# Two normalised convolutions on eight cores: an earlier start for GpSimd's differences, a fifth output buffer, another queue for the last tile's store, and a last unit but one in two strips

### Which function is being tuned?

```python
def reference(x, L0_conv_w, L1_conv_weight, L1_conv_bias):
    # _gn: mean and variance over groups of 2 channels (4 groups), then (v - m) / sqrt(s + eps)
    # _L0_conv_ref: depthwise 13 x 13, reflect padding
    # _L1_conv_ref: 8 -> 8 channels, 3 x 3, edge padding, weights = sign(w) * mean(|w|), plus bias
    x = x + _L0_conv_ref(_gn(x), L0_conv_w)
    x = x + _L1_conv_ref(_gn(x), L1_conv_weight, L1_conv_bias)
    return x
```

### What was edited?

1. GpSimd: the in-place difference of tile 0 waits for the statistics of channel 0 alone to have read their data (a new semaphore, `channel_read`), and the in-place difference of tile 4 (the first of channel 1) waits for those of the group; before, tile 0 waited for the group.
2. A fifth output buffer, `spare_out`, in SBUF (8 KB a partition; the memory reserved for dynamic DMA is set to 2048 to make room); the sums of units 2, 3 and 4 wait for tiles 29, 30 and 31, and the sum of unit u waits for the store of unit u - 5.
3. The store of the last tile (31) is issued by SyncE, as soon as the tile is summed and ahead of the loads of unit 11 on; before, ScalarE issued it behind the two squares of that tile.
4. Unit 35 is multiplied, summed and stored one window at a time.

```diff
+NO = 5
-        yout = [both_weights[:, 0:2 * UC].bitcast(F32)]
+        yout = [both_weights[:, 0:2 * UC].bitcast(F32), sb("spare_out", [P, UC])[:]]
...
+        def stores_of(u):
+            return 2 if u in (0, UNITS - 2, UNITS - 1) else 1
         def unit_stored(u):
-            twice = (u % 4 == 0) + (u == UNITS - 1)
-            return stored[u % 4], 16 * (u // 4 + 1 + twice)
+            return stored[u % NO], 16 * sum(stores_of(v) for v in range(u % NO, u + 1, NO))
...
             sp.wait_ge(rows_ready, SUB * CHUNKS)
+            sp.dma_start(*tile_rows(CHUNKS - 1)).then_inc(y_stored[(CHUNKS - 1) % Y_TILES], 16)
             for u in range(EARLY_U + 3, UNITS):
                 load_unit(u)
...
                 mix(n, DOWN)
-                if n % GROUP_CHUNKS == 0:
+                if n == 0:
+                    pool.wait_ge(channel_read, 1)
+                elif n == TILES:
+                    pool.wait_ge(part_mean_ready, 1)
+                elif n % GROUP_CHUNKS == 0:
                     pool.wait_ge(part_mean_ready, n // GROUP_CHUNKS + 1)
                 mix(n, UP)
...
-                if u + 1 < UNITS:
+                if u + 2 < UNITS:
                     convolve(u, windows(u)).then_inc(u_conv_done, 1)
+                elif u + 1 < UNITS:
+                    for win in windows(u):
+                        convolve(u, (win,)).then_inc(u_conv_done, 1)
                 else:
                     for half in range(2):
                         convolve(u, windows(u), (half,)).then_inc(u_conv_done, 1)
...
             square_rows(CHUNKS - 1, 1)
             square_rows(CHUNKS - 1, 0)
-            store_tile(CHUNKS - 1)
...
+                elif u == UNITS - 2:
+                    for w in range(2):
+                        act.wait_ge(added[u % UN], u // UN + 1 + w)
+                        act.dma_start(y2[q + STEP * w:q + STEP * (w + 1), :, :].rearrange("r c e -> (r c) e"),
+                                     out[C:P - C, w * W:(w + 1) * W]).then_inc(stored[u % NO], 16)
...
+                    if g == 0 and unit == NBN - 1:
+                        last.then_inc(channel_read, 1)
...
-                if 1 <= u <= Y_TILES:
-                    dve.wait_ge(*tile_stored(CHUNKS - 1 - Y_TILES + u))
-                if u >= 4:
-                    dve.wait_ge(*unit_stored(u - 4))
-                if u + 1 < UNITS:
+                if NO - Y_TILES <= u < NO:
+                    dve.wait_ge(*tile_stored(CHUNKS - NO + u))
+                if u >= NO:
+                    dve.wait_ge(*unit_stored(u - NO))
+                if u + 2 < UNITS:
                     add_banks(u, 0, 4)
+                elif u + 1 < UNITS:
+                    add_banks(u, 0, 2)
+                    dve.wait_ge(u_conv_done, u + 2)
+                    add_banks(u, 2, 4)
                 else:
+                    dve.wait_ge(u_conv_done, u + 2)
                     add_banks(u, 0, 1)
-                    dve.wait_ge(u_conv_done, u + 2)
+                    dve.wait_ge(u_conv_done, u + 3)
                     add_banks(u, 1, 2)
...
-    nc = bacc.Bacc("TRN2", target_bir_lowering=False, num_devices=CORES)
+    nc = bacc.Bacc("TRN2", target_bir_lowering=False, num_devices=CORES, dynamic_dma_scratch_size=2048)
```

More of the change, by code:

```diff
@@ L180, in build @@
         average_ready, act_gate_ready = sem("average_ready"), sem("act_gate_ready")
+        channel_read = sem("channel_read")
         wmax_ready, dve_step = sem("wmax_ready"), sem("dve_step")
@@ L202, in build @@
         added = [sem(f"added{s}") for s in range(UN)]
-        stored = [sem(f"stored{s}") for s in range(4)]
+        stored = [sem(f"stored{s}") for s in range(NO)]
         def part_rows(t):
@@ L238, in piece_of, with tile_rows @@
             return piece_loaded[k % 3][n], 16 * (k // 3 + 1)
+        def tile_rows(n):
+            k, t = divmod(n, TILES)
+            s, q = n % Y_TILES, RB * A_T * t
+            tile = yst[:, s * SUB * PY:(s + 1) * SUB * PY]
+            rows = y1[k:k + 1, q:q + RB * A_T, :].rearrange("k (a r) w -> (k r) a w", r=RB)
+            rows = rows.rearrange("r a (c j) -> r c a j", c=CB)
+            rows = rows.rearrange("r c a j -> (r c) a j")
+            return rows, tile.rearrange("p (a j) -> p a j", a=A_T)
         def tile_stored(n):
@@ L402, in _ @@
             copy_shared_rows(UNITS - 1)
-            for s in range(4):
-                sp.wait_ge(*unit_stored(UNITS - 4 + (s - UNITS) % 4))
+            for u in range(UNITS - NO, UNITS):
+                sp.wait_ge(*unit_stored(u))
         @block.gpsimd
@@ L596, in store_tile @@
             def store_tile(n):
-                k, t = divmod(n, TILES)
-                s, q = n % Y_TILES, RB * A_T * t
-                tile = yst[:, s * SUB * PY:(s + 1) * SUB * PY]
                 act.wait_ge(rows_ready, SUB * (n + 1))
[L602 to L605, removed]
+                act.dma_start(*tile_rows(n)).then_inc(y_stored[n % Y_TILES], 16)
             def high_weights(k):
@@ L690, in store_unit @@
                 act.wait_ge(*unit_added(u))
-                out, q = yout[u % 4], 2 * STEP * u + 1
+                out, q = yout[u % NO], 2 * STEP * u + 1
                 if u == 0:
@@ L696, in store_unit @@
                                  out[C:P - C, W:]).then_inc(stored[0], 16)
+                elif u == UNITS - 2:
[3 more added lines that the diff above has]
+                                     out[C:P - C, w * W:(w + 1) * W]).then_inc(stored[u % NO], 16)
                 elif len(windows(u)) == 2:
                     act.dma_start(y2[q:q + 2 * STEP, :, :].rearrange("(w r) c e -> (r c) w e", w=2),
-                                 out[C:P - C, :].rearrange("p (w e) -> p w e", w=2)).then_inc(stored[u % 4], 16)
+                                 out[C:P - C, :].rearrange("p (w e) -> p w e", w=2)).then_inc(stored[u % NO], 16)
                 else:
@@ L704, in store_unit @@
                         act.dma_start(y2[q:H, :, cols].rearrange("r c e -> (r c) e"),
-                                     out[C:P, cols]).then_inc(stored[u % 4], 16)
+                                     out[C:P, cols]).then_inc(stored[u % NO], 16)
             act.wait_ge(vr_ready, 1)
@@ L914, in add_banks @@
                 nc.vector.scalar_tensor_tensor(
-                    out=yout[u % 4][:, cols], in0=acc[:, bank + b0:bank + b1, :].rearrange("p b e -> p (b e)"),
+                    out=yout[u % NO][:, cols], in0=acc[:, bank + b0:bank + b1, :].rearrange("p b e -> p (b e)"),
                     scalar=oscale[:], in1=yin[u % UN][:, cols], op0=ALU.mult, op1=ALU.add).then_inc(added[u % UN], 1)
```

### What does the profiler show before the change?

One profiled execution on the slowest core, in us unless ns is written; L12 is line 12 of the kernel. 1 busy time (PEld: TensorE's weight loads), 2 busy tenths in 40 slices (PEclk: granted clock), 3 DMA queues, 4 the chain that ended last, 5 costly groups with the idle time before them and its releaser, 6 DMA issues.

```text
span 601.2 us, 8076 instructions; the slowest of 8 cores (591.3 to 601.2 us)
## 1 busy us (share of the span) xinstructions
PE 529.5 (88%) x2914; PEld 238.9 (40%) x2914; DVE 505.7 (84%) x583; ACT 411.7 (68%) x453; POOL 130.9 (22%) x69
## 2 busy tenths in 40 slices
PE   0008899999999999999999999599799999999995
PEld 0003334434443434443434444245355555555552
DVE  3779999889999889999889975395788888887794
ACT  0027768686878678786878775397688888677860
POOL 1044334443434444244433420000000000000000
PEclk9999989999999999999999999889799999999998
DMA  8984899989889989785487999999899999999866
GB/s 224 323 264 127 243 327 260 285 230 265 255 242 249 283 238 284 207 232 155 110 203 183 250 283 248 255 284 323 302 326 343 342 334 342 326 322 337 292 228 206
DMA packets 112254, 158.32 MB, mean 263 GB/s; under 512 B 6495, under 2 KB 85215, under 8 KB 112215
## 3 DMA queue, kind: packets, MB, share of 16 engines
q1 hardware_dynamic: 37234, 90.70, 52.8%
q10 hardware_dynamic: 74981, 67.11, 36.6%
HBM read 74.82 MB, written 67.11 MB: 236 GB/s over the span
## 4 chain that ended last, share of the span: by engine, by line
PE 53%; DMA 29%; DVE 9%; SPq 5%; issue 2%; ACT 1%; DVEq 0%; ACTq 0%
PE acc L451 37%; DMA x<-y 11%; PE acc L467 10%; DMA y<-yst 6%; DMA sides<-y 6%; PE acc L532 4%; DMA x<-in_xb 3%; DVE halves L825 3%; SPq L279 2%; DVE xbn L746 2%; DMA sides<-sides 2%; SPq L335 2%; DMA sides<-halves 2%; DVE yst L838 1%; SPq L321 1%
## 5 line engine op out<-in xcount | busy, mean ns | idle before, releaser
L451 PE MATMUL acc<-halves,both_weights 128*128 128x512 f16 x1152 | 262.9, 384 | 9.6 <-DVE both_weights L818 7.2
L532 PE MATMUL acc<-x,sign 128*128 128x512 f16 x584 | 179.2, 389 | 8.7 <-DVE yst L914 4.5
L451 PEld LDWEIGHTS acc<-halves,both_weights 128*128 128x128 f16 x1152 | 109.2, 99 | 158.6 <-issue 28.4
L825 DVE SCALAR_TENSOR_TENSOR halves<-x,gain,halves 128x1040 f16<-128x1040 f32 x64 | 95.5, 1494 | 15.7 <-ACT halves L576 15.6
L419 POOL TENSOR_TENSOR mixed<-x 128x1040 f32<-128x1040 f32 x32 | 64.6, 2018 | 139.9 <-DVE halves L825 129.7
L897 DVE TENSOR_TENSOR x<-halves,x 128x2048 f16<-128x2048 f32 (+2 forms) x39 | 83.8, 2151 | 10.2 <-ACT x L664 10.1
L746 DVE BATCH_NORM_STATS2 xbn<-x 128x6 f32<-128x508 f32 (+1 forms) x128 | 79.1, 669 | 15.3 <-DMA x<-in_xb 15.0
L838 DVE SCALAR_TENSOR_TENSOR yst<-acc,unscale,halves_y 128x1024 f32<-128x1024 f32 x64 | 81.8, 1277 | 10.5 <-PE acc L469 7.4
L584 ACT ACTIVATE halves_y<-acc,level,unscale 128x1024 f32<-128x1024 f32 x32 | 38.5, 1204 | 67.5 <-PE acc L469 34.7
L593 ACT ACTIVATE square_buf<-yst,unlevel 128x1024 f16<-128x1024 f32 x64 | 72.7, 1136 | 16.6 <-DVE yst L838 16.6
L419 POOL TENSOR_TENSOR x<-x 128x1040 f32<-128x1040 f32 x32 | 66.0, 2062 | 81.3 <-DVE halves L825 56.6
(11 more groups left out here) (91 smaller groups left out, 401.9 us busy)
## 6 DMA issues: line engine op xcount, KB each, us to landing
y<-yst ACTq DMA_DIRECT2D x32, 1024.0 KB, 6.9
x<-in_xb SPq DMA_DIRECT2D x56, 520.0 KB, 6.2
y<-yst ACTq DMA_DIRECT2D x27, 896.0 KB, 10.4
x<-y SPq DMA_DIRECT2D x31, 448.0 KB
sides<-halves SPq DMA_DIRECT2D x96, 130.0 KB, 4.6
x<-y SPq DMA_DIRECT2D x18, 512.0 KB, 8.6
y<-both_weights ACTq DMA_DIRECT2D x8, 896.0 KB, 10.6
x<-in_xb SPq DMA_DIRECT2D x8, 585.0 KB, 6.6
```

Of the source, the lines that this page charges most:

```text
L451: mm = nc.tensor.matmul(sums(part)[:, a:a + 4, :], wt[k % 2][:, w:w + P], part_rows(src[r])[:, a:a + 4, j:j + J_OUT], start=starts and j = ...
L532: mm = nc.tensor.matmul(out, wt, src[:, c0 + tap - 1:c1 + tap - 1, 1:1 + J_OUT], start=first, stop=last)
L825: nc.vector.scalar_tensor_tensor(out=part_rows(lo[m % RING]), in0=part_source(n, part), scalar=gain[g % 2][:], in1=part_rows(hi[m % RING]) ...
```

### How fast was the old version?

| what | value |
|---|---|
| time, median of 3 runs | 608.62 us (604.97 to 608.83) |
| profiled execution, its own time | 602.97 us |
| span of its slowest core (core 2) | 601.2 us (all cores 591.3 to 601.2) |
| busy: TensorE / VectorE / ScalarE / GpSimd | 529.5 / 505.7 / 411.7 / 130.9 us |
| granted TensorE clock, core 2 | 0.980 |
| first product of stage one | 46.80 us |
| store of tile 31 (chain of waits) | from 384.75 us, for 37.47 us |
| GB/s in the slices of 15 us from 391 us on | 284 323 302 326 343 342 334 342 326 322 337 292 228 206 |
| HBM read / written | 74.82 / 67.11 MB |

### What did the forecast say?

It took the first stage as bound by TensorE once started, the second by TensorE and close to the transfers' limit. Start 1.5, turn 2.5 and end 0.7 sum to 4.7 us, giving 603.9 us, range 599.5 to 608.5.

### Did it help?

Change in run time: -0.36%.

| | before | after |
|---|---|---|
| median, same chips | 606.36 us (21 runs) | 604.39 us (21 runs) |
| ratio | | 0.9964, 95% interval 0.9946 to 0.9981 |
| profiled execution: time; span of the slowest core | 602.97; 601.2 us | 605.08; 603.2 us (core 6; all 593.1 to 603.2) |

The kernel is faster by 0.36%, 2.2 us by the ratio (2.0 us by the two medians): surely more than nothing, and less than half of the 4.7 us that were summed. The one profiled execution after happens to be longer than the one before, so totals are not compared by it; stages are, and in the mean of the eight cores.

What follows compares the result with a forecast made beforehand.

Steps and rivals of the forecast that it cites:

- the turn: Into the second stage: the fourth sum's wait for the last tile's store goes; 2.5 us counted of TensorE's 4.5.
- the start: Ahead of the first product: GpSimd's differences no longer run against the weight work; TensorE starts about 1.5 us earlier.
- the end: Last units: the last unit but one is summed in halves; the last two sums and stores come about 0.7 us earlier.
- The slack that the prediction counted on: Behind the turn: slices of 323, 302 and 326 GB/s against 340 leave about 3 us of the transfers' slack.
- case for a slower kernel: SyncE's queue: the 1 MB store holds back loads from the twelfth unit on, the 4.8 us wait grows; 611 us.

Runs made afterwards that it cites:

- the start alone: Only GpSimd's differences start earlier, against the kernel before: 603.12 us (12 runs) against 604.94, ratio 0.9974.
- the end alone: Only unit 35 goes window by window (sums and stores), four output buffers, against the kernel before: 602.80 us (12 runs) against 604.94, ratio 0.9972.

### Why was the prediction right in its direction and wrong at the turn?

The prediction said 603.9 us, 4.7 us less: 1.5 from the start, 2.5 from the turn, 0.7 from the end. Measured were 604.39 us and 2.2 us less. That the two times lie so close is luck: the prediction counted from 608.62 us, the median of three executions, and the kernel before took 606.36 us in the median of 21. This baseline was 2.3 us too high, and the gain of 4.7 us was 2.5 us too large. Two of the three terms were off, and in opposite directions.

**The main cause.** The gain comes from the start and the end, and the middle of the change takes part of it back. With the start alone the ratio was 0.9974 (1.6 us), with the end alone 0.9972 (1.7 us), with the fifth buffer and the moved store together, and nothing else, 1.0020 (1.2 us slower). These add up to 0.9966; the whole change measured 0.9964.

**The start: right.** The prediction read from the timeline that two small operations of VectorE (0.61 us in all when alone) took 2.41 us because GpSimd was working beside them, that the low half behind them began only when GpSimd ended, and that 1.5 us of this lay ahead of the first product. With the start alone, 7.9 us instead of 9.5 passed from the aggregation to the mixed weights on every core, and the kernel was 1.6 us faster. The Trainium skill, GPSIMD Engine Reference, section "Specifications", says that GpSimd shares its SBUF interfaces with VectorE and contends with VectorE's instructions of two SBUF inputs; these are such instructions, and 2.41 us against 0.61 agrees.

**The turn: the step that failed.** The prediction saw that VectorE's fourth sum waited up to 6 us for the last tile's store and TensorE 4.5 us behind it, that this wait would go, and that transfers would take part of it back; it then counted 2.5 us as kept, from slices in which they moved less than 340 GB/s. The wait did go. But nothing of it was kept. With the fifth buffer alone, the time from the sum of unit 0 to that of unit 6 fell from 32.3 to 30.1 us and that from unit 6 to unit 34 rose from 149.1 to 151.2: 181.3 us instead of 181.4, and a ratio of 1.0009. The slack that the prediction counted on was not there. It came from one core, the slowest: that core moved 290 GB/s from 415 to 430 us, but the mean of the eight was 326, and 339 from 430 to 445, as much as from 460 to 550. And where fewer bytes moved, the DMA engines were no less busy in the mean of the cores: their busy share was 1.06 from 400 to 415 us at 316 GB/s, and 0.99 in the two stretches behind, against 0.98 from 460 to 550. With the fifth buffer alone the three stretches carried 319, 326 and 340 GB/s, hardly more than the 316, 326 and 339 before. That the transfers are the limit behind the turn was shown by leaving 12.8 MB of stores out of the kernel with the fifth buffer and the moved store: unit 6 to 34 then took 147.9 us on every core, 28 times TensorE's 5.28, ScalarE waited for no transfer, and the ratio was 0.9915 instead of 1.0020. The Trainium skill, DMA: Bandwidth & Descriptors, section "Where 436 GB/s comes from", gives about 358 GB/s as the limit of HBM for a core, half of the 716 of a stack. The traces of the kernels with all stores show 335 to 341 GB/s in the mean of the cores from 450 to 500 us, close below it.

**The turn: one wait that was read as two.** The prediction went on that "later TensorE waits for loads, 4.8 us at once", and its case for a slower kernel had this wait grow. That reading was wrong. The 4.8 us are a wait of TensorE's weight load, and they are the same idle time as the 4.5 us, ahead of the same product (timeline of the kernel before, core 2):

```profile
424.78 0.14 PEld L532 LDWEIGHTS acc<-x,sign 128*128 128x128 f16 x2 [4.76 <-issue]
424.81 1.01 PE L532 MATMUL acc<-x,sign 128*128 128x512 f16 x2 [4.51 <-DVE yst L914]
```

The waits for loads were ScalarE's, 12.1 us in 7 waits on that core, and the longest was 3.5 us.

**The turn: a cost that was taken for a gain.** The prediction expected that the last tile's store would land sooner on SyncE's queue and counted that as good. It did land sooner, 17.2 to 21.0 us after its issue with the fifth buffer and the moved store, instead of 37 us (core 2 of the kernel before). But the loads from unit 11 on stood behind it: the two loads of unit 11 took 15.0 us to issue instead of 1.3 (one core of each), and from 400 to 415 us the cores moved 274 to 293 GB/s instead of 309 to 322. That is lost where bytes are the limit: from unit 0 to unit 34 the three kernels with the store on that queue took 182.4 to 184.5 us, the four with it on ScalarE's queue 181.3 to 182.1. The mean of the cores' spans rose by 1.6 us with the moved store alone, by 2.2 with both, and by nothing (596.2 against 596.3) with the buffer alone. In the slowest core's time the moved store alone gave 1.0025 with an interval of 0.9998 to 1.0051, so this cost is shown by the traces and the mean of the cores, not by that ratio. The prediction's case for a slower kernel named just this mechanism, with 611 us; it came true at about 1 to 2 us, where 611 us lay 7 above the forecast. The packets show that the store then goes nearly alone: its rows are packets of 512 bytes and the loads' are of 4 KB, and the middle 90% of its packets started within 3.7 us, with 45 to 51 GB/s of larger packets beside them; on ScalarE's queue it took 16.0 to 17.9 us, beside 243 to 248 GB/s (mean of the cores, worked out from the trace's packets). In these stretches all packets together moved about 300 GB/s either way, so why fewer bytes move around them stays open. The Trainium skill, DMA: Bandwidth & Descriptors, section "Queues, rings and completion order", says that each DMA engine goes round between queues packet by packet; by that rule a store in another queue goes beside the loads and is drawn out, and the 37 us against 17 to 21 agree.

**The end: right in kind, too small.** The prediction counted 0.7 us from earlier sums and issues. With the end alone it was 1.9 us on the trace (14.3 to 12.4 us from the sum of unit 34 to the end) and 1.7 us in time. The sums were the smaller part of it. Counted from the sum of unit 34, the two sums of the last unit began at 6.70 and 7.92 us instead of 7.55 and 8.21, and the last one ended at 8.67 us instead of 8.95, 0.3 us earlier, the same on every core. The larger part lay behind it: from the last sum to the end of the span it took 3.7 us instead of 5.4 in the mean of the cores. Before, the 896 KB of unit 35 were issued at 7.7 us, just ahead of the last unit's two stores, and the second of these took 1.44 us to issue, until about 10.4 us; with the first half of unit 35 issued at 4.0 us already, it took 0.34 us, until 9.05, on all cores but one. The 2.06 us for issuing these two stores stood in the prediction, without the question why.

### What carries over to other kernels?

A wait that vanishes may be worth nothing where the stage behind it goes at the pace of its transfers, as here; add the parts on both sides of it over all cores, as their sum (181.4 us, then 181.3) tells more than either. Where the stage is bound by its transfers, be wary of a store of small rows in front of the loads on their queue, even if it lands in half the time. Before two waits are counted, look whether they stand ahead of the same instruction. At the end of a kernel count the transfers still to drain behind the last sum, and send the last large output in pieces.

### What did the runs show of the hardware that was not expected?

- The DMA engines' busy share did not tell how many bytes moved: 1.03 at 250 GB/s and 1.02 at 307, in the same stretch of two kernels.
- How long the fourth sum waits at the turn differs from core to core in one execution (in the kernel before from none on three cores to 6.1 us on a fourth), and it is made up for later: the three kernels with four output buffers and the store on ScalarE's queue split their 181.4 to 182.1 us as 32.3 + 149.1, 30.9 + 150.8 and 31.6 + 150.4.
- The wait can cost more than its length. In the kernel before, the sum waited 6.0 us on core 2, and from unit 0 to unit 6 that core took 37.2 us against 29.9 on the cores without a wait, 7.3 us more. TensorE was nearly idle for 5 us (0.49 us busy), and its granted clock was 0.50 in the 5 us behind, the lower of its two levels, 1.2 GHz (by stretch: start and end, us, busy time of PE, PEld, DVE, ACT and POOL with counts, granted clock, DMA share, GB/s):

```profile
420.00:425.00 5.00, 0.49 (x4) 0.15 (x3) 2.68 (x2) 0.68 (x2) 0.00 (x0) 0.83 0.92 344
425.00:430.00 5.00, 5.00 (x15) 1.99 (x14) 5.00 (x3) 4.51 (x5) 0.00 (x0) 0.50 0.80 230
```

- The time that ScalarE takes to issue a store differs with what it issued shortly before: the last one, of 240 KB, took 1.44 us to issue when a store of 896 KB had been issued 1.3 us ahead of it, and 0.34 us when the second half of that store had gone 2.1 us ahead.
